# Residual and bias summed in DRAM ahead of time, and a norm that DMA turns instead of TensorE

## The chip, the cores and the metric

The kernel runs on all eight cores of one Trainium2 chip; each core computes one of eight sequences with the same program, and the cores exchange nothing. The metric is device time in microseconds of the slowest core. The kernel before takes 2079.31 us (median of 3 runs, 2078.56 to 2081.32).

## The reference

A causal attention layer over x (2048 tokens, 1024 wide, 16 heads, scores multiplied by a table of relative positions) is followed by a feed-forward stage of two layers. What matters here, per core:

```
x1   = layernorm(softmax(mask(q k^T * a_k) / 8) v @ Wo + bo + x)      # no gain, no offset
for l in 0, 1:
    h  = shift_token(x1);  q, k, v = split(h @ wqkv)                  # second half of the columns
    x2 = x1 + local_attention(rotary(l2norm(q)), ..., v) @ wo         # one token later
    h  = shift_token(x2)
    h  = (h - mean) / sqrt(var + 1e-5) * ln_g + ln_b
    a, g = split(h @ w1 + b1);  x1 = x2 + (a * gelu(g)) @ w2 + b2
out  = layernorm(x1)
```

The kernel was written to match this with one final norm over the second layer's output.

## The kernel before, in words

Five engine programs are written out by one list of tasks, `TIMELINE`, sorted by a hand-made due time (`put(at, kind, n, ...)`). Every engine walks the same list and emits its own instructions for the kinds it knows, so the due times set the order on TensorE (PE), VectorE (DVE), ScalarE (ACT), GpSimd (POOL) and SyncE (SP, which only issues DMAs). Each engine is in order: an instruction that waits holds all behind it.

Three stages follow each other.

- Dense attention, `D0` onward, some 75 to 560 us of the profile: 8 pairs of heads, 36 units of scores each (`U`, `X`), with the projections of the next pair woven in (`DQ`, `DK`, `DV`). GpSimd loads each pair's weights (`gpsimd_load`, L1368, from `wqk`), multiplies the causal mask in (`gpsimd_tri`, L1405) and issues 82 casting copies of the feed-forward weights from DRAM to DRAM (`gpsimd_precast`, L1435). All these DMAs stand in GpSimd's one queue (q0); SyncE's are in q1. At the very start GpSimd issues the loads of the transposed input, `xB` (L1383), in four pieces: projection block b waits for piece b.
- The passage from 520 to 740 us. The output projection `OP` has 16 chunks of 128 tokens (`tensor_out`, L708). VectorE adds each to a residual chunk, and the first norm follows (`L1S`, `L1R`, `L1N`, `L1A`, stored by `L1O`). The residual is loaded by `sync_residual` (L1562) into X[0], X[1], X[2] and four buffers S3 (`sync_stage`); then GpSimd adds the bias bo onto it with an accumulating DMA (`gpsimd_bias_rows`, L1422). Between the chunks runs the local attention of block 0 (`V`, `QK`, `NR`, `S`, `AV`, `WO`), which needs chunks 0 to 3 only.
- The blocks: 2 layers of 4 blocks of 512 tokens, n = 0 to 7. Feed-forward of block n (`F`, 65 slots: 43 of L858 into the hidden, 22 of L879 back out) is interleaved with the local attention of block n+1. The last slots of the attention work are `WO` and then the norm: `XS` makes the half shifted by one token by DMA, `ST` its statistics, `RS` the root on ScalarE, `AP` (`vector_apply`, L1131) subtracts and scales, `TN` turns the 512x1024 rows in eight groups of four 128x128 f32 transposes on TensorE (L741), and ScalarE takes each out of PSUM with gain and offset (`scalar_normed`, L1324) into HN. The feed-forward of the next block starts when HN is complete. In VectorE's list `WR` for the first half of the columns (L1162, adding the finished feed-forward output from PSUM to X) stands right behind `AP`, and TensorE's second half (slot 54 of 65) may not overwrite those banks before it.

Feed-forward weights come through a ring of ten buffers (`sync_ffn_weights`, L1650), issued by SyncE nine slots ahead. `TD` (L1672) is the one existing transposing DMA: it turns a bf16 copy of x from DRAM for the next block's projections.

Of the kernel before, what the change touches and what calls it, by code (L numbers as in the profile page):

```python
# [38 lines left out]
def prepack(inputs):  # L39
# [49 lines left out]
    for l in (0, 1):  # L89
# [19 lines left out]
        for s, u in enumerate(FSLOTS):  # L109
# [33 lines left out]
class Sig:  # L143
# [134 lines left out]
def timeline():  # L278
# [64 lines left out]
    for ch in range(12):  # L343
        put(D0 + 4 * NU + 30 + 8 * ch if ch < 6 else start + 28.3 + 0.6 * (ch - 6), "AB", 0, ch)
    for j in range(4):
        put(start + 25, "LDS", 0, 12 + j)
        put(start + 34.3 + 0.6 * j, "AB", 0, 12 + j)
    for ch in range(16):
        for dh in range(2):
            g = 2 * ch + dh  # L350
# [7 lines left out]
        put(at + 0.2, "L1S", 0, ch)
        put(at + 1.5, "L1R", 0, ch)
        put(at + 2.3, "L1N", 0, ch)  # L360
        put(at + 3.0, "L1A", 0, ch)
        put(at + 4.2, "L1O", 0, ch)
    put(start - 3, "ONES", 0)
    put(start + 57.2, "LDB", 0)
    put(3 * PHASE + 2, "LDB", 4)
    for n in range(8):
# [7 lines left out]
        put(base - 8 if n else D0 + 7 * NU + 1, "TRIG", n)  # L374
# [23 lines left out]
        for i in range(4):  # L398
# [1396 lines left out]
```

## Time and profile before

| | us |
|---|---|
| median of 3 runs | 2079.31 |
| the profiled execution's own time | 2085.1 |
| its span, slowest core (core 3) | 2083.6 |
| spans of the eight cores | 2072.0 to 2083.6 |
| TensorE busy | 1852.9 (89%) |
| VectorE busy | 895.7 (43%) |
| ScalarE busy | 996.6 (48%) |
| GpSimd busy | 584.8 (28%) |
| DMA queue q1 (SyncE), share of 16 engines | 39.0% |
| DMA queue q0 (GpSimd), share of 16 engines | 28.7% |

A share of busy time is an average over the three stages. In the blocks TensorE is busy in nearly every slice; in the first third it is not, and there the DMA engines are. The rows further down are from the trace of core 3. "busy before [x <- y]" on a row is idle time of that engine and what ended it.

### The profile page before, as it was taken

The page shows a single profiled execution, that of the slowest core. Times are in us where ns is not written, and L with a number is a line of the kernel's source. Part 1 is how long each engine was busy: PE and PEld are TensorE (multiplying, and loading weights), DVE is VectorE, ACT ScalarE, POOL GpSimd, SP SyncE. Part 2 cuts the span into 40 slices and gives each one's busy share as a digit, 9 for nine tenths or more (in the row PEclk, how much of TensorE's full clock was granted, in tenths as well). Part 3 has the DMA queues.
Part 4 walks back from the last instruction along what each step waited for, and adds up shares of the span by engine and source line. Part 5 has one row for each costly group of instructions (what it writes and reads, how often), then busy time and mean ns, then how long its engine had stood idle before and what let it go on. Part 6 is the DMA issues. An engine that isn't in the chain of part 4 may idle for free.

```text
span 2083.6 us, 29950 instructions; the slowest of 8 cores (2072.0 to 2083.6 us)
## 1 busy us (share of the span) xinstructions
PE 1852.9 (89%) x9112; PEld 777.1 (37%) x9112; DVE 895.7 (43%) x1488; ACT 996.6 (48%) x1191; POOL 584.8 (28%) x617
## 2 busy tenths in 40 slices
PE   6899998487977589999999999999999999999996
PEld 2333332122322233443443344344344344434442
DVE  2444433243455534515435343552544533545322
ACT  0477777388653237327525623723633561472310
POOL 4334333343133033124214312221312422331100
PEclk9999999798897899999999999999999999999998
DMA  9389999999647874454765766677568456634752
GB/s 132 61 112 104 110 127 133 130 135 124 121 132 182 198 186 117 140 194 138 174 195 155 171 190 181 151 210 225 144 173 235 139 157 195 204 97 129 207 153 98
DMA packets 148348, 320.79 MB, mean 154 GB/s; under 512 B 45442, under 2 KB 50306, under 8 KB 145252
## 3 DMA queue, kind: packets, MB, share of 16 engines
q1 hardware_dynamic: 134724, 239.56, 39.0%
q0 software_dynamic: 13472, 79.31, 28.7%
q8 instruction: 82, 1.34, 0.3%
q14 instruction: 70, 0.57, 0.1%
HBM read 340.43 MB, written 74.98 MB: 199 GB/s over the span
## 4 chain that ended last, share of the span: by engine, by line
PE 69%; ACT 10%; issue 7%; DVE 6%; DMA 3%; another core or an unknown queue 2%; SPq 1%; POOL 1%; ACTq 0%; DVEq 0%; POOLq 0%
PE PS L858 21%; PE PS L879 15%; PE PS L654 6%; PE PS L768 5%; PE PS L593 4%; PE PS L635 3%; PE PS L814 3%; PE PS L829 2%; PE PS L757 2%; PE PS L589 2%; ACT M L1194 2%; PE PS L796 2%; ACT M L1203 2%; PE PS L741 1%
## 5 line engine op out<-in xcount | busy, mean ns | idle before, releaser
L858 PE MATMUL PS<-M 128*128 128x512 bf16 (+1 forms) x2752 | 653.0, 382 | 4.0 <-ACT M L1344 2.2
L858 PEld LDWEIGHTS PS<-M 128*128 128x128 bf16 (+1 forms) x2752 | 260.5, 99 | 316.7 <-issue 40.0
L1194 ACT ACTIVATE M<-PS,DS 128x1024 bf16<-128x1024 f32 (+1 forms) x288 | 297.3, 1064 | 134.7 <-DVE PS L956 74.6
L879 PE MATMUL PS<-M 128*128 128x512 bf16 (+1 forms) x1408 | 331.9, 380 | 0.0
L1146 DVE SCALAR_TENSOR_TENSOR M<-PS,COL,M 128x512 bf16<-128x512 f32 (+1 forms) x176 | 130.5, 748 | 269.6 <-PE PS L858 145.8
L1529 POOL TENSOR_TENSOR M<-M,MSK 128x256 bf16<-128x256 bf16 (+1 forms) x152 | 141.1, 928 | 327.4 <-ACT M L1312 327.4
L1312 ACT ACTIVATE M<-PS,LMX 128x1024 bf16<-128x1024 f32 (+3 forms) x152 | 158.8, 1045 | 141.1 <-PE PS L796 135.4
L879 PEld LDWEIGHTS PS<-M 128*128 128x128 bf16 (+1 forms) x1408 | 137.2, 98 | 168.9 <-issue 28.2
L654 PE MATMUL PS<-M 128*128 128x512 bf16 (+3 forms) x640 | 169.0, 368 | 32.8 <-POOL M L1415 30.3
L593 PE MATMUL PS<-M 128*128 128x512 bf16 x512 | 144.8, 393 | 24.9 <-DMA M<-xB 19.3
L1513 POOL TENSOR_TENSOR M<-M 128x512 bf16<-128x512 bf16 x64 | 70.6, 1103 | 326.4 <-DVE M L1066 260.2
L635 PE MATMUL PS<-M 64*128 64x512 bf16 (+7 forms) x880 | 113.8, 310 | 45.5 <-ACT M L1194 44.5
L1344 ACT ACTIVATE M<-PS,COL 128x512 f32<-128x512 f32 (+1 forms) x176 | 114.0, 684 | 83.3 <-PE PS L858 82.1
L1540 POOL TENSOR_TENSOR M<-M 128x1024 f32<-128x1024 f32 x32 | 74.2, 2348 | 273.0 <-DVE M L1137 240.4
L768 PE MATMUL PS<-M 128*128 128x512 bf16 x512 | 122.5, 382 | 16.4 <-DVE M L1077 14.7
L1162 DVE TENSOR_TENSOR M<-M,PS 128x512 f32<-128x512 f32 x64 | 41.8, 689 | 187.1 <-PE PS L879 187.1
L956 DVE TENSOR_TENSOR PS<-PS,GNT 128x288 f32<-128x288 f32 (+1 forms) x96 | 53.0, 553 | 125.7 <-PE PS L635 125.2
L1066 DVE CAST M<-PS 128x512 bf16<-128x512 f32 x64 | 44.3, 692 | 144.7 <-PE PS L768 144.7
L635 PEld LDWEIGHTS PS<-M 64*128 64x128 bf16 x880 | 34.0, 94 | 164.0 <-issue 163.8
L1332 ACT ACTIVATE M<-PS,COL 128x512 bf16<-128x512 f32 x64 | 49.6, 778 | 90.3 <-PE PS L741 90.1
L654 PEld LDWEIGHTS PS<-M 128*128 128x128 bf16 x640 | 51.3, 100 | 106.2 <-issue 72.4
L796 PE MATMUL PS<-M 64*128 64x512 bf16 (+1 forms) x448 | 57.8, 305 | 37.1 <-ACT M L1312 37.1
(114 smaller groups left out, 2099.5 us busy)
## 6 DMA issues: line engine op xcount, KB each, us to landing
M<-wfB SPq DMA_DIRECT2D x520, 256.0 KB, 3.3
wfB<-wfH POOLq DMA_DIRECT2D x64, 512.0 KB, 27.1
M<-wlB SPq DMA_DIRECT2D x64, 512.0 KB, 5.4
wlB<-wlH POOLq DMA_DIRECT2D x16, 512.0 KB, 17.5
M<-boH POOLq DMA_DIRECT2D x16, 512.0 KB, 15.3
M<-TrigH SPq DMA_DIRECT2D x8, 1024.0 KB, 7.3
x1spill<-M SPq DMA_DIRECT2D x16, 512.0 KB, 4.2
xmid<-M SPq DMA_DIRECT2D x16, 512.0 KB, 5.6
```

The source lines that it names most:

```text
L593: mm = e.matmul(k.gbank(g), w, v.XB[:, c, 512 * t.i:512 * t.i + 512], start=c == 0, stop=c == 7)
L635: mm = e.matmul(s[:, 512 * h + lo:512 * h + hi], v.K[p % 2][rows, 128 * piece.c:128 * piece.c + 128], q[rows, at:at + hi - lo], start=True ...
L654: mm = e.matmul(k.bank(2, h)[:, piece.q:piece.q + piece.hi - piece.lo], v.V[p // 4][:, piece.c, p % 4, 64 * h:64 * h + 128], v.A[:, n % 7, ...
L768: mm = e.matmul(k.gbank(g), w[:, c, side, :], v.HT[:, c, :], start=c == 0, stop=c == 7)
L796: mm = e.matmul(k.bank(2, h)[:, part.lo:part.hi], v.KR[rows, t.i, key:key + 128], v.Q[rows, t.i, part.lo:part.hi], start=True, stop=True)
L858: mm = e.matmul(out, w[:, c, 0:rows], v.HN[n % 2][:, c, :], start=c == 0, stop=c == 7)
L879: mm = e.matmul(k.bank(i // 2, i % 2), v.MC[0:rows, kk, 128 * i:128 * i + 128], w[0:rows, kk % 2, :], start=kk == 0, stop=kk == 21)
L1146: e.scalar_tensor_tensor(v.MC[0:rows, kk, :], k.bank(in_bank(u) // 2, in_bank(u) % 2)[0:rows, :], k.COL[0:rows, n // 4, kk:kk + 1], v.G[kk ...
L1194: e.activation(v.A[:, n % 7, :, lo:512], s[:, :, lo:512], AF.Exp, bias=v.bias[p % 2][:, u.qt:u.qt + 1]).then_inc(*k.s.prob.tick(n))
L1312: e.activation(a[:, :, lo:hi], k.ps[2][:, :].rearrange("p (h t) -> p h t", h=2)[:, :, lo:hi], AF.Exp, bias=k.LMX[:, 4 + l:5 + l], scale=8. ...
L1344: e.activation(v.G[kk % 2][lo:hi, :], k.bank(in_bank(u) // 2, in_bank(u) % 2)[lo:hi, :], AF.Gelu, bias=k.COL[lo:hi, n // 4, 22 + kk:23 + k ...
L1529: e.tensor_tensor(a, a, mask, op=ALU.mult).then_inc(*k.s.smask.tick(q))
```

## The change

Two things are moved and one is computed otherwise.

1. Residual plus bias. A new DRAM tensor `xbo` is filled with x by four copies of 2 MB issued by SyncE (`XC`), and GpSimd adds bo onto it in DRAM by 16 accumulating DMAs (`AB`, now at due times from `D0 + 70` to `D0 + 145`). All residual loads read `xbo`, and the first of them waits for all 16. GpSimd no longer adds bias rows in SBUF.
2. The passage. Output chunks 6 to 12 are due earlier and further apart, chunks 13 to 15 behind `WO` of block 0. The norm of 13 to 15 stands behind `AP` of block 0.
3. The block norm. `AP` is four scalar_tensor_tensor instructions per chunk instead of two tensor_scalar (gain and offset rows in a new buffer GB, loaded by SyncE, `LDG`), writes bf16 rows, and `TN` is two transposing DMAs per chunk from SBUF to SBUF, issued by SyncE. TensorE's transposes and ScalarE's evictions for `TN` are gone (256 transposes and 64 activations).

```diff
+LATE_STAGE = 25
+LAST_NORM = 65
@@ timeline()
-    for ch in range(12):
-        put(D0 + 4 * NU + 30 + 8 * ch if ch < 6 else start + 28.3 + 0.6 * (ch - 6), "AB", 0, ch)
-    for j in range(4):
-        put(start + 25, "LDS", 0, 12 + j)
-        put(start + 34.3 + 0.6 * j, "AB", 0, 12 + j)
+    for b in range(4):
+        put(D0 + 12 + 8 * b, "XC", 0, b)
+    for ch in range(16):
+        put(D0 + 70 + 5 * ch, "AB", 0, ch)
+    for j in range(3):
+        put(start + LATE_STAGE, "LDS", 0, 12 + j)
+    put(ended + 0.3, "LDS", 0, 15)
...
-            else:
-                at = start + 33 + g - 12
+            elif ch < 13:
+                at = start + 30 + 1.25 * (g - 12)
+            else:
+                at = start + 52 + 0.9 * (g - 26)
...
-        put(base - 8 if n else D0 + 7 * NU + 1, "TRIG", n)
+        put(base - 4 if n else D0 + 7 * NU + 1, "TRIG", n)
...
-            put(base + 56.3 + 0.4 * i, "AP", n, i)
-            put(base + 57.9 + 0.1 * i, "B2", n, i)
+            put(base + 56.3 + 0.6 * i, "AP", n, i)
+            put(base + 57.0 + 0.6 * i, "TN", n, i)
+            put(base + 57.9 + 0.1 * i if n else 4.5 + 0.1 * i, "B2", n, i)
...
-        for d in range(8):
-            put(base + 59.4 + 0.7 * d, "TN", n, d)
+        put(base + 25, "LDG", n)
@@ vector_apply
-    e.tensor_scalar(v.XN[:, t.i, :], k.X[t.n % 3][:, t.i, 0:512], mu, rs, op0=ALU.subtract,
-                    op1=ALU.mult).then_inc(*k.s.ap.tick(t.n, t.i, 0))
-    e.tensor_scalar(v.XS[:, t.i, :], v.XS[:, t.i, :], mu, rs, op0=ALU.subtract,
-                    op1=ALU.mult).then_inc(*k.s.ap.tick(t.n, t.i))
+    for h in range(2):
+        e.scalar_tensor_tensor(scaled[h], halves[h], mu, v.GB[:, 0, h, :], op0=ALU.subtract,
+                               op1=ALU.mult).then_inc(*k.s.scaled.tick(t.n, t.i, h))
+    for h in range(2):
+        e.wait_ge(*k.s.scaled.at(t.n, t.i, h))
+        done = (t.n, t.i) if h else (t.n, t.i, "first")
+        e.scalar_tensor_tensor(v.HB[:, t.i, 512 * h:512 * h + 512], scaled[h], rs, v.GB[:, 1, h, :], op0=ALU.mult,
+                               op1=ALU.add).then_inc(*k.s.ap.tick(*done))
@@ gpsimd_bias_rows
-    e.dma_start(out=x_chunk(k, v, ch), in_=k.boH, accum_op=ALU.add).then_inc(*done.tick(ch))
+    if ch % 4 == 0:
+        e.wait_ge(*(k.s.ld_xp0, k.s.ld_xp1, k.s.ld_xp2, k.s.ld_xp3)[ch // 4].at())
+    e.dma_start(out=k.xbo[128 * ch:128 * ch + 128, :], in_=k.boH, accum_op=ALU.add,
+                max_dma_last_dim=4096).then_inc(*k.s.ld_xc.tick(ch))
@@ new
+def sync_residual_copy(k, e, b):
+    e.dma_start(out=k.xbo[512 * b:512 * b + 512, :], in_=k.xN[512 * b:512 * b + 512, :]
+                ).then_inc(*(k.s.ld_xp0, k.s.ld_xp1, k.s.ld_xp2, k.s.ld_xp3)[b].tick())
+def sync_normed(k, e, v, n, i):
...
+    e.wait_ge(*k.s.ap.at(n, i))
+    for h in range(2):
+        done = (n, i) if h else (n, i, "first")
+        e.dma_start_transpose(out=v.HN[n % 2][:, 4 * h:4 * h + 4, 128 * i:128 * i + 128],
+                              in_=v.HB[:, i, 512 * h:512 * h + 512]).then_inc(*k.s.ld_hn.tick(*done))
@@ sync_residual
     if half == 0:
+        e.wait_ge(*k.s.ld_xc.at(15))
         e.wait_ge(*k.s.ctxd.at(4 * NU - 1))
-        e.dma_start(out=k.X[0], in_=k.xN[0:512].rearrange("(i p) f -> p i f", p=128)
+        e.dma_start(out=k.X[0], in_=k.xbo[0:512].rearrange("(i p) f -> p i f", p=128)
```

Two places of the new order matter. The first is SyncE at the start of the program, before the change (wlB0 is the bf16 copy of a layer's local weights, xN is x in DRAM):

```order
L1558 DMA ROW<-rowH1 128x128
L1559 DMA EYE<-EyeH 128x128
L1565 DMA M<-xN 128x4x1024 [waits s_ctxd]
L1567 DMA M<-xN 128x2x1024
L1595 DMA M<-TrigH 128x2048 [waits s_made]
```

and after it:

```order
L1552 DMA ROW<-rowH1 128x128
L1553 DMA EYE<-EyeH 128x128
L1557 DMA xbo<-xN 32x16384 x4
L1565 DMA M<-xbo 128x4x1024 [waits ld_xc,s_ctxd]
L1567 DMA M<-xbo 128x2x1024
L1600 DMA M<-TrigH 128x2048 [waits s_made]
```

The four copies have due times inside the dense stage, but nothing ahead of them on SyncE waits, so they are issued right behind the small tables.

The second is VectorE at the end of the local attention of a block, here block 4, before the change (STL and MVL are statistics, RSL the reciprocal root; L1162 is `WR`):

```order
L1128 BN_AGGR MVL<-STL 128x2 [waits s_stat]
L1135 TENSOR_SCALAR M<-M,MVL,RSL 128x512 [waits s_rs]
L1137 TENSOR_SCALAR M<-M,MVL,RSL 128x512
L1135 TENSOR_SCALAR M<-M,MVL,RSL 128x512
L1137 TENSOR_SCALAR M<-M,MVL,RSL 128x512
...
L1162 TENSOR_TENSOR M<-M,PS0 128x512 [waits s_b2,ld_lr,s_w2m]
```

and after it (L1176 is `WR`):

```order
L1133 BN_AGGR MVL<-STL 128x2 [waits s_stat]
L1146 SCALAR_TENSOR_TENSOR M<-M,MVL 128x512 [waits s_rs,ld_gb]
L1146 SCALAR_TENSOR_TENSOR M<-M,MVL 128x512
L1151 SCALAR_TENSOR_TENSOR M<-M,RSL 128x512 [waits s_scaled] x2
...
L1146 SCALAR_TENSOR_TENSOR M<-M,MVL 128x512 [waits s_ap]
L1146 SCALAR_TENSOR_TENSOR M<-M,MVL 128x512
L1151 SCALAR_TENSOR_TENSOR M<-M,RSL 128x512 [waits s_scaled] x2
L1176 TENSOR_TENSOR M<-M,PS0 128x512 [waits s_b2,ld_lr,s_w2m]
```

Eight instructions of the norm stood ahead of the first `WR`, and sixteen stand there now; its place behind them is the same.

## Rows read from the trace of the kernel before

**Rows 1.** The page: busy share of the 16 DMA engines in 40 equal slices of the span, in tenths.

```profile
DMA  9389999999647874454765766677568456634752
```

**Rows 2.** Timeline of TensorE, first 60 us: start us, us, engine, line, op, tiles, count [idle before <- releaser].

```profile
19.25 6.45 PE L593 MATMUL PS<-M 128*128 128x512 bf16 x16 [19.25 <-DMA M<-xB]
...
53.30 3.62 PE L593 MATMUL PS<-M 128*128 128x512 bf16 x16
```

**Rows 3.** The line of the `xB` loads: issue times, then time to landing.

```profile
L1383 POOL DMA_DIRECT2D M<-xB x4: 873/882/913, 2.3 to 5.5; - x4
...
DMA to landing us min/median/max: 16.8/30.9/40.7
```

**Rows 4.** DMA queues, 10 to 50 us: packets, MB written, share of the 16 engines.

```profile
q0 software_dynamic: 4630, 5.79, 99.5%
```

**Rows 5.** DMA queues, 200 to 240 us, with casting copies alone.

```profile
q0 software_dynamic: 360, 4.62, 104.4%
```

**Rows 6.** DMA queues, 310 to 357 us, casting copies beside the residual load.

```profile
q0 software_dynamic: 426, 4.90, 88.7%
q1 hardware_dynamic: 365, 1.50, 13.0%
```

**Rows 7.** Stretches: busy us (instructions) of PE, PEld, DVE, ACT, POOL; clock; DMA share; GB/s.

```profile
600.00:615.00 15.00, 8.22 (x27) 2.53 (x26) 9.75 (x14) 6.37 (x10) 6.51 (x6) 0.89 0.83 246
...
648.00:652.00 4.00, 0.00 (x0) 0.00 (x0) 0.00 (x0) 0.00 (x0) 0.00 (x0) 0.71 1.07 210
```

**Rows 8.** Waits, 340 to 400 us: engine, line <- releaser: us, times, longest.

```profile
POOL M L1432 <- DMA M<-xN: 38.7, 1, 38.7
...
PE PS L654 <- POOL M L1415: 28.4, 2, 28.0
```

**Rows 9.** The last load of `wqk`: issue on GpSimd, then time to landing.

```profile
398.65 0.90 POOL L1372 DMA_DIRECT2D M<-wqk  x1
...
DMA to landing us min/median/max: 17.6/17.6/17.6
```

**Rows 10.** Timeline of TensorE: the first matmul that reads those weights.

```profile
450.03 0.60 PE L593 MATMUL PS<-M 128*128 128x512 bf16 x2
```

**Rows 11.** Timeline of VectorE, end of block 3's norm: first normalising instruction, first `WR`.

```profile
1228.68 0.55 DVE L1135 TENSOR_SCALAR M<-M,MVL,RSL 128x512 f32<-128x512 f32 x1 [2.07 <-ACT RSL L1321]
...
1233.95 2.61 DVE L1162 TENSOR_TENSOR M<-M,PS 128x512 f32<-128x512 f32 x4 [1.52 <-PE PS L879]
```

**Rows 12.** Timeline of VectorE: two scalar_tensor_tensor lines from SBUF in a row.

```profile
624.04 0.75 DVE L1082 SCALAR_TENSOR_TENSOR M<-M,COL 128x512 f32<-128x512 f32 x1
624.71 1.29 DVE L1091 SCALAR_TENSOR_TENSOR M<-M 128x512 bf16<-128x512 f32 x2
```

**Rows 13.** Timeline of TensorE in the same block: second transpose group, slot 54, next feed-forward.

```profile
1235.69 0.66 PE L741 MATMUL PS<-EYE,M 128*128 128x128 f32 x4
1236.19 1.03 PE L879 MATMUL PS<-M 128*128 128x512 bf16 x4
...
1258.63 3.63 PE L858 MATMUL PS<-M 128*128 128x512 bf16 x16
```

**Rows 14.** Timeline of TensorE behind an idle time of 7 us.

```profile
653.87 4.89 PE L721 MATMUL PS<-M 128*128 128x512 bf16 x16 [7.15 <-DVE M L1043]
```

**Rows 15.** Timelines of VectorE and TensorE in the passage.

```profile
653.03 1.28 DVE L1043 TENSOR_TENSOR M<-M,PS 128x512 f32<-128x512 f32 x2 [10.88 <-DMA M<-boH]
...
655.98 1.29 DVE L1043 TENSOR_TENSOR M<-M,PS 128x512 f32<-128x512 f32 x2
...
696.08 1.41 DVE L1119 TENSOR_TENSOR M<-M,PS 128x512 f32<-128x512 f32 x2
...
736.76 3.57 PE L757 MATMUL PS<-M 128*128 128x512 bf16 x8 [10.10 <-DMA M<-wlB]
```

**Rows 16.** The line of the existing transposing DMA: issue ns min/median/max, then landing.

```profile
L1672 SPq DMA_TRANSPOSE M<-xb x28: 1217/1272/10883, 720.9 to 1696.7; - x28
...
DMA to landing us min/median/max: 3.4/5.1/16.0
```

More of the change, by code:

```diff
@@ L132, in prepack @@
             np.concatenate([qs[l], ks[l]]).reshape(1, 128), (128, 128)).astype(f32).copy()
+        sh[f"gbH{l}"] = np.broadcast_to(
+            np.concatenate([lg[l], lb[l]]).reshape(1, 2048), (128, 2048)).astype(f32).copy()
         sh[f"b2H{l}"] = np.broadcast_to(b2[l].reshape(1, 1024), (128, 1024)).astype(f32).copy()
@@ L354, in timeline @@
                 at = D0 + 7 * NU + 22 + 2 * (g - 8)
+            elif ch < 13:
+                at = start + 30 + 1.25 * (g - 12)
             else:
-                at = start + 33 + g - 12
+                at = start + 52 + 0.9 * (g - 26)
             put(at, "OP", 0, ch, dh)
[L358 to L362, printed above, removed]
+        if ch < 13:
+            for kind, step in (("L1S", 0.2), ("L1R", 1.5), ("L1N", 2.3), ("L1A", 3.0), ("L1O", 4.2)):
+                put(at + step, kind, 0, ch)
+        else:
+            for kind, step in (("L1S", -6.8), ("L1R", 0.2), ("L1N", 0.3), ("L1A", 0.4), ("L1O", 0.5)):
+                put(start + LAST_NORM + step + 0.2 * (ch - 13), kind, 0, ch)
     put(start - 3, "ONES", 0)
-    put(start + 57.2, "LDB", 0)
+    put(start + LAST_NORM + 2, "LDB", 0)
     put(3 * PHASE + 2, "LDB", 4)
@@ L543, in local_views @@
     v.RI = [k.at(199696 + 2048 * j, 512, F32) for j in range(2)]
-    v.XN = k.at(186384, 2048, F32).rearrange("p (i t) -> p i t", i=4)
+    v.GB = k.at(186384, 2048, F32).rearrange("p (s h t) -> p s h t", s=2, h=2)
+    v.HB = k.at(155664, 4096, BF16).rearrange("p (i t) -> p i t", i=4)
+    v.TF = [k.at(163856 + 2048 * j, 512, F32) for j in range(2)]
     v.XS = k.at(194576, 2048, F32).rearrange("p (i t) -> p i t", i=4)
@@ L1597, in sync_program @@
             sync_turned(k, e, v, t.n, t.i)
+        elif t.kind == "TN":
+            sync_normed(k, e, v, t.n, t.i)
+        elif t.kind == "LDG":
+            e.wait_ge(*k.s.qn.at(t.n, 7))
+            e.dma_start(out=v.GB.rearrange("p s h t -> p (s h t)"), in_=k.gbH[t.n // 4]).then_inc(*k.s.ld_gb.tick(t.n))
         elif t.kind == "XS":
@@ L1617, in sync_stage @@
         e.wait_ge(*k.s.prob.at(NG - 1))
-    e.dma_start(out=v.S3[ch - 12], in_=k.xN[128 * ch:128 * ch + 128, :]
+    e.dma_start(out=v.S3[ch - 12], in_=k.xbo[128 * ch:128 * ch + 128, :]
                 ).then_inc(*(k.s.ld_s0, k.s.ld_s1, k.s.ld_s2, k.s.ld_s3)[ch - 12].tick(ch))
@@ L1674, in sync_turned @@
                           ).then_inc(*k.s.ld_ht.tick(n, i))
+def sync_normed(k, e, v, n, i):
+    if n == 0 and i == 0:
+        e.wait_ge(*k.s.st_s0.at(12))
+        e.wait_ge(*k.s.op.at(31))
+    elif n == 1 and i == 0:
+        e.wait_ge(*k.s.st_s1.at(13))
+        e.wait_ge(*k.s.st_s2.at(14))
+    elif i == 0:
+        e.wait_ge(*k.s.fm.at(n - 2, 42))
+    e.wait_ge(*k.s.ap.at(n, i))
[3 more added lines that the diff above has]
+                              in_=v.HB[:, i, 512 * h:512 * h + 512]).then_inc(*k.s.ld_hn.tick(*done))
 def sync_shift(k, e, v, t):
```

88 lines of the change are left out of this document (37 added, 51 removed), and 6 rows, old and new, of the table DMA_SIGNALS.

## The prediction

> **What bounds the kernel now.** I read the busy slices of the page first, then the waits stage by stage, then the timelines around each place that the change touches. The DMA engines are at nine tenths in nearly every slice of the first quarter and far lower later [rows 1]. So three stages have three limits. At the start TensorE waits 19.3 us for the first piece of the input, and after that it has each piece just in time [rows 2]. In the dense stage the DMA engines are full: the casting copies alone write 4.62 MB in 40 us, so they read 9.24 MB, 346 GB/s both ways together [rows 5]. When the residual load joins them, q0 falls to 4.90 MB in 47 us and q1 gets 1.50 MB: three times 4.90 plus 1.50 is again about 345 GB/s [rows 6]. More traffic does not run beside this, it queues. There is one long stall: GpSimd waits 38.7 us for that residual load before it may add the bias, the causal mask stands behind it on GpSimd, and TensorE loses 28.0 us [rows 8]. In the blocks TensorE is full, and the question is what VectorE does just ahead of `WR`.
>
> **The start: four copies (+34 us).** SyncE has nothing to wait for, so the copies of 8.39 MB go out as soon as its ten small tables are issued, while the input pieces are loading: the last is issued at 5.5 us, lands 40.7 us later, at 46.2 [rows 3], and is read at 53.3 [rows 2], a cover of 7.1 us. The copies cost between 34 us (8.39 MB at the 246 GB/s of the plain residual load in SBUF) [rows 7] and 48 us (16.8 MB read and written at 346 GB/s) [rows 5]. How the two queues share is the point. With the residual load in q1, the trace shows 365 packets there beside 426 in q0 in the same 47 us [rows 6], nearly one for one. The input's packets are small (5.79 MB in 4630, 1.25 KB each) [rows 4]; the copies' rows are 16384 elements long in the instruction, so each of their packets is far larger. Then the input waits for nearly the whole copy: 46.2 + (34 to 48) - 53.3 = +27 to +41; I take +34. If q1 had to give way the cost would be 0 to 5.
> The Trainium skill (DMA: Bandwidth & Descriptors, Queues, rings and completion order) says that each DMA engine takes turns between its queues packet by packet. The packet counts agree. By that rule this term is the full copy; by a fair share of bytes it would be less only if the copy outlasted the input, so the sum changes by some us at most.
>
> **The dense stage (+13 us).** The 28.0 us stall goes, since GpSimd waits only for copies long landed. What is late next are the weights of the next head pair: q0 now carries 16 accumulations ahead of or among its loads, into a queue that is full. Before, the last `wqk` load is issued at 398.7 and lands at 416.2 [rows 9]; its first reader runs at 450.0 [rows 10], which without the stall is 422.0. Ahead of it were one accumulation and the residual load of 3.1 MB; now there are 16, and the residual load waits for them, which takes some 6 us out. One accumulation costs between 2.5 us (0.52 MB at 210 GB/s, the bias rows into SBUF with nothing beside them) [rows 7] and 4.5 us (1.57 MB read, read and written at 346 GB/s). So the load lands at 416.2 + 15 x (2.5 to 4.5) - 6 = 447.7 to 477.7, and TensorE stalls 26 to 56 us for it, in place of 28: -2 to +28. At 3.5 us: 462.7, 40.7 of stall, +13. If the DMA engines had room after all, the term would be -28.
> The Trainium skill (HBM Reference, the specification of bandwidth) gives about 358 GB/s for one core of a pair. It says the same as the 345 of two stretches, and the upper price would be 4.4 us in place of 4.5.
>
> **The passage (-12 us).** VectorE waited 10.9 us for the bias rows before chunk 6 [rows 15]; gone. Of its work before the last add of block 0 (ends 697.5, [rows 15]) the chunks 13, 14 and half of 15 move behind it. A chunk is two adds and two statistics, 2.95 us from one to the next (653.03 to 655.98) [rows 15]: 7.4 us. So the last add comes 18.3 us sooner. From there to the first projection of block 1 were 39.3 us (736.76, waiting for its weights, queued on SyncE behind the last store of the first norm) [rows 15]. That tail grows by the slower apply, 16 x 0.67 instead of the 3.75 us worked out for the blocks below, 7.0 us, less 1 us for adds no longer between. Net -12; bounds -20 (the tail hides the apply) and -4 (the three late norms cost their 5 us on the tail too, and the weights land late in a busy queue). The eight transposes of block 0 cost nothing more: TensorE waits there anyway.
>
> **The blocks (+20 us).** TensorE loses eight groups of four transposes per block, each 0.50 us to its neighbour's start [rows 13]: 4.0 us. VectorE's first normalising instruction starts at 1228.68; the first `WR` starts at 1233.95 after 1.52 us idle, so the eight instructions took 3.75 us, 0.47 each [rows 11]. Now 16 scalar_tensor_tensor stand between. From SBUF with f32 out the next starts 0.67 us later, and two with bf16 out take 1.29 us [rows 12]: 16 x 0.67 = 10.7, so `WR` starts at 1239.4, takes 0.65 (2.61 for four), and slot 54 starts at 1240.2, where it was at 1236.19 [rows 13]. Six of the eight transpose groups stood behind that point: -3.0. `WR` frees a bank every 0.65 us where TensorE spends two matmuls, half of 1.03: +0.5. So the next block, at 1258.63 before [rows 13], starts 1.5 us later. TensorE now idles 5.8 us before slot 54; behind an idle 7.2 us the 16 matmuls took 4.89 us [rows 14] where 16 usually take 3.62 [rows 2]: +1.3 at the lower clock. So +2.8 per block, for the seven norms beside a feed-forward +20. Bounds: 0.61 apart and no loss of clock, +0.6 (4 in all); 0.75 apart, no overlap, and twice the clock loss, +5.4 (38). ScalarE's 64 evictions go, at nothing: it is idle there. The transposing DMAs wait on SyncE for each `AP`, with weight loads behind; the ring is nine slots, some 15 us, ahead, and the last turned rows should land at 1239.4 + 2.5 (two issues) + 6 = 1248, 10 us before they are read [rows 16]. GpSimd's b2 rows start 7 us later, wanted a block later.
>
> **Sum.** 34 + 13 - 12 + 20 = +55 on the profiled execution's own 2085.1 us (span 2083.6), which gives 2140. The median of the runs is 5.8 us lower, so 2079.3 + 55 = 2134.
>
> **Rivals.**
> - *The copies give way* (start +5), the rest as above: 2134 - 29 = 2105. For it: q0 was faster than q1 per MB in [rows 6]. Against: not per packet.
> - *The stall just goes.* The copies give way, and the DMA engines have room for the accumulations: -28 in the dense stage, +5, -12, and the lower +4 in the blocks: 2079 - 31 = 2048. This ends faster than before. It decides from the point where an accumulation costs under 2.4 us and q0 still takes its weights within 60 us. For it: the stall of 28.0 us is real. Against: the 345 GB/s in both stretches.
> - *The transposes are late.* The line's worst issue took 10.9 us and its worst landing 16.0 [rows 16]. With both, the last rows arrive at 1239.4 + 10.9 + 16 = 1266, 6 us behind need (1258.63 + 1.5), seven times: 2134 + 42 = 2176. Against: the medians are 1.3 and 5.1.
> - *The apply hides.* The new instructions start 0.47 us apart, as the old ones did: `WR` at 1236.2, slot 54 0.7 us later than before, a block -1.8 instead of +2.8: 2134 - 32 = 2102. Against: no row with two tensor operands is that fast.
>
> **Chances.** The forecast 0.50, copies give way 0.18, stall just goes 0.14, transposes late 0.10, apply hides 0.08. Differences within 0.2%, some 4 us, can't be told from no change. Faster by more: 0.14 and the tail of the mixed cases, 0.17; no difference 0.03; slower 0.80. The likeliest case's own range, with its terms not all at one end, is 2110 to 2163. For 8 in 10 I go from 2086, which takes in copies that give way and a hidden apply but leaves out most of the faster case, to 2172, short of late transposes.
>
> **What would show it.** Right: the third and fourth block of projections start 30 us late behind `xB`; DMA still full to 550 us, and a wait of TensorE or its loads on `wqk` in the dense stage with no wait on GpSimd's mask; VectorE's add of chunk 6 without its 10.9 us; in each block 4 to 6 us idle before slot 54, ended by `WR`, and blocks some 3 us longer. Wrong: input pieces on time; dense stage ending 28 us sooner; idle before the first matmul of a feed-forward, ended by a transposing DMA; or no idle at slot 54.

## The result, and the profile after

The kernel after takes 2204.27 us (median of 4 runs) where the kernel before takes 2080.26 us: a ratio of 1.0594, 95% interval 1.0573 to 1.0614. The forecast was 2134 us, in a range of 2086 to 2172. The sign was right; of +124 us only +55 was foreseen. (In some executions the cores of one die show a lower granted clock and take longer, one of these four among them; ratios and the medians in the experiments leave them out, and in runs 6 and 7, where cores 4 to 7 stand slightly lower in every execution, the blocks are compared on cores 0 to 3.) The profiled execution took 2202.19 us with a span of 2200.7 us, against 2085.1 and 2083.6 before: +117.1 in both.

Page of the kernel after: the span, then busy tenths and granted clock in 40 slices. The DMA row answers to [rows 1].

```profile
span 2200.7 us, 29328 instructions; the slowest of 8 cores (2187.3 to 2200.7 us)
...
PE   0789887655786828989999998998999988999896
...
PEclk9999999878998969999999999999999999999998
DMA  9749999999995574646656566587576665834852
```

The first slice of TensorE is empty, and slices 8 to 10 fall to 6, 5 and 5. The DMA engines are at nine tenths from slice 4 up to slice 12; before it was up to slice 10. The waits of TensorE name the causes.

Waits of TensorE in the kernel after (line <- releaser: us, times, longest):

```profile
PE PS L604 <- DMA M<-wqk: 62.3, 3, 36.0
PE PS L604 <- DMA M<-xB: 61.6, 1, 61.6
...
PE PS L884 <- DVE M L1176: 37.4, 7, 5.8
...
PE PS L863 <- DMA M<-M: 32.9, 1, 32.9
...
PE PS L762 <- DMA M<-wlB: 15.1, 2, 13.2
PE PS L600 <- DMA M<-wvP: 8.3, 1, 8.3
```

Four marks on TensorE's timeline cut a run into stages: the first matmul of the dense scores, the first projection of block 0 (`V`, L757 before, L762 after), the same of block 1, and the end. The table has the median over the eight cores of each stage, so that no single core decides; the differences add up to that of the spans within 1 us.

| stage, us | before | after | difference | forecast |
|---|---|---|---|---|
| start, to the first scores | 67.9 | 120.2 | +52.3 | +34 |
| dense stage, to the first projection of block 0 | 506.1 | 542.0 | +35.9 | +13 |
| passage, from there to that of block 1 | 159.3 | 163.7 | +4.4 | -12 |
| blocks, to the end | 1343.9 | 1368.6 | +24.7 | +20 |
| span | 2077.7 | 2194.0 | +116.3 | +55 |

The blocks came out near what was worked out. The start, the dense stage and the passage each cost 16 to 23 us more.

**The start.** TensorE after, first 110 us (start, us, line, count, idle before and releaser); it answers to [rows 2]:

```profile
61.62 5.61 PE L604 MATMUL PS<-M 128*128 128x512 bf16 x16 [61.62 <-DMA M<-xB]
75.55 8.92 PE L600 MATMUL PS<-M 128*128 128x512 bf16 x32 [8.32 <-DMA M<-wvP]
84.31 3.62 PE L604 MATMUL PS<-M 128*128 128x512 bf16 x15
...
105.11 3.62 PE L604 MATMUL PS<-M 128*128 128x512 bf16 x15
```

DMA queues after, 20 to 30 us (packets, MB written, share of 16 engines):

```profile
q1 hardware_dynamic: 41, 1.70, 100.8%
q0 software_dynamic: 42, 0.04, 4.5%
```

The line of the `xB` loads after answers to [rows 3]:

```profile
L1383 POOL DMA_DIRECT2D M<-xB x4: 873/880/907, 2.3 to 5.5; - x4
...
DMA to landing us min/median/max: 59.2/80.9/89.5
```

In these 10 us the two queues moved 41 and 42 packets, one for one. A packet of q1 has 41 KB in the mean: 26 of the 41 are rows of 64 KB, the other 15 are of 4 bytes. Those of q0 have 1 KB. So the input nearly stands still while the copies run, and the first piece is hit just as the last one is: it lands 42 us late, the last 49 us. TensorE then waits once more, 8.3 us for wvP, weights that stand between the input pieces in q0 (7.7 to 13.6 us on the eight cores). It waits for no further piece of the input on any core.

**The blocks.** VectorE after at the end of block 3's norm, which answers to [rows 11]:

```profile
1330.61 1.41 DVE L1146 SCALAR_TENSOR_TENSOR M<-M,MVL 128x512 f32<-128x512 f32 x2 [2.49 <-ACT RSL L1333]
...
1341.22 2.47 DVE L1176 TENSOR_TENSOR M<-M,PS 128x512 f32<-128x512 f32 x4
```

TensorE in the same block, against [rows 13]:

```profile
1329.83 6.72 PE L884 MATMUL PS<-M 128*128 128x512 bf16 x27
1342.04 21.67 PE L884 MATMUL PS<-M 128*128 128x512 bf16 x86 [5.49 <-DVE M L1176]
1363.64 2.55 PE L863 MATMUL PS<-M 128*128 128x512 bf16 x11
```

Stretches around this idle time (busy us and instructions of PE, PEld, DVE, ACT, POOL; then the granted clock, DMA share, GB/s):

```profile
1329.00:1336.00 7.00, 7.00 (x31) 2.78 (x29) 5.39 (x9) 0.98 (x3) 0.00 (x0) 1.00 0.26 72
1336.00:1342.00 6.00, 0.55 (x2) 0.09 (x1) 6.00 (x10) 0.00 (x0) 0.56 (x1) 0.74 0.63 136
1342.00:1348.00 6.00, 5.81 (x19) 2.36 (x21) 1.69 (x3) 0.00 (x0) 6.00 (x3) 0.69 0.71 110
1348.00:1354.00 6.00, 6.00 (x30) 2.70 (x29) 0.00 (x0) 0.00 (x0) 2.71 (x2) 1.00 0.98 349
```

The sixteen instructions took 10.6 us (10.7 foreseen). `WR` follows at once, and TensorE idles 5.5 us before slot 54 (5.8 foreseen). The clock stands at 0.74 and 0.69 during and just after the gap, which costs six microseconds at 0.69 some 1.9 us (1.3 foreseen). The period of this block, from one feed-forward to the next, is 1363.64 - 1185.96 = 177.7 us, where it was 174.2: +3.5 against +2.8 foreseen. The seven waits of L884 are 37.4 us in all.

**The transposing DMAs** are no problem in the blocks. Their line after, against [rows 16]:

```profile
L1699 SPq DMA_TRANSPOSE M<-M x64: 1188/1254/1558, 794.0 to 2046.6; - x64
...
DMA to landing us min/median/max: 2.4/2.5/6.3
```

The worst issue is 1.6 us, not 10.9, the worst landing 6.3 us, not 16.0. Only the first feed-forward waits for them, where TensorE has no other work.

### The profile page after: what moved, and what is told of

It is laid out like the page before. It is cut to its first block, busy times and chain, and to the rows that moved or that the text cites. A ratio compares the mean times of both kernels' runs of the same rounds, so it can differ in the third digit from the quotient of the medians.

```text
span 2200.7 us, 29328 instructions; the slowest of 8 cores (2187.3 to 2200.7 us)
## 1 busy us (share of the span) xinstructions
PE 1820.1 (83%) x8682; PEld 749.1 (34%) x8856; DVE 949.9 (43%) x1552; ACT 946.9 (43%) x1127; POOL 584.8 (27%) x617
## 4 chain that ended last, share of the span: by engine, by line
PE 61%; ACT 11%; DVE 9%; issue 9%; another core or an unknown queue 6%; SPq 1%; DMA 1%; POOL 0%; DVEq 0%; ACTq 0%; POOLq 0%
PE PS L863 21%; PE PS L884 10%; PE PS L665 5%; PE PS L773 5%; PE PS L604 3%; PE PS L646 3%; PE PS L819 3%; PE PS L762 3%; ACT M L1208 2%; PE PS L834 2%; PE PS L600 2%; PE PS L801 2%; ACT M L1217 2%; ACT M L1324 1%
## 5 line engine op out<-in xcount | busy, mean ns | idle before, releaser
L884 PE MATMUL PS<-M 128*128 128x512 bf16 (+1 forms) x1381 | 334.6, 391 | 39.0 <-DVE M L1176 37.4
L884 PEld LDWEIGHTS PS<-M 128*128 128x128 bf16 (+1 forms) x1408 | 139.5, 100 | 229.1 <-issue 84.9
L1507 POOL TENSOR_TENSOR M<-M 128x512 bf16<-128x512 bf16 x64 | 70.5, 1102 | 297.1 <-DVE M L1071 229.6
L1344 ACT ACTIVATE M<-PS,COL 128x512 f32<-128x512 f32 (+1 forms) x176 | 113.9, 684 | 81.6 <-PE PS L863 80.5
L1293 ACT CAST M<-PS 128x512 bf16<-128x512 f32 x32 | 18.5, 584 | 215.7 <-PE PS L762 215.7
L1176 DVE TENSOR_TENSOR M<-M,PS 128x512 f32<-128x512 f32 x64 | 40.7, 685 | 162.4 <-PE PS L884 162.4
L604 PEld LDWEIGHTS PS<-M 128*128 128x128 bf16 x512 | 41.7, 99 | 187.3 <-issue 157.3
L1401 POOL TENSOR_TENSOR M<-M 128x512 bf16<-128x512 bf16 x64 | 67.3, 1057 | 120.3 <-DVE M L908 84.5
L646 PEld LDWEIGHTS PS<-M 64*128 64x128 bf16 x880 | 34.2, 95 | 162.8 <-issue 162.6
```

The lines of the kernel that those rows point to most:

```text
L604: mm = e.matmul(k.gbank(g), w, v.XB[:, c, 512 * t.i:512 * t.i + 512], start=c == 0, stop=c == 7)
L646: mm = e.matmul(s[:, 512 * h + lo:512 * h + hi], v.K[p % 2][rows, 128 * piece.c:128 * piece.c + 128], q[rows, at:at + hi - lo], start=True ...
L884: mm = e.matmul(k.bank(i // 2, i % 2), v.MC[0:rows, kk, 128 * i:128 * i + 128], w[0:rows, kk % 2, :], start=kk == 0, stop=kk == 21)
L1344: e.activation(v.G[kk % 2][lo:hi, :], k.bank(in_bank(u) // 2, in_bank(u) % 2)[lo:hi, :], AF.Gelu, bias=k.COL[lo:hi, n // 4, 22 + kk:23 + k ...
```

## The experiments

What each theory expects was written before its run. Stages are medians over the eight cores of the profiled execution, as above; the last column is the median time of the runs. On cores 0 to 3 alone the blocks of runs 6 and 7 are 1368.4 and 1366.6 us, where the kernel after has 1368.6.

| run | start | dense | passage | blocks | waits on wqk | us |
|---|---|---|---|---|---|---|
| before | 67.9 | 506.1 | 159.3 | 1343.9 | 0 | 2080.3 |
| after | 120.2 | 542.0 | 163.7 | 1368.6 | 61.4 | 2203.5 |
| 1 no sum in DRAM | 67.5 | 474.1 | 161.1 | 1368.0 | 0 | 2080.4 |
| 2 no additions | 120.7 | 473.3 | 162.8 | 1367.7 | 0 | 2134.7 |
| 3 copies after the input | 67.8 | 562.9 | 162.9 | 1368.2 | 80.5 | 2168.9 |
| 4 WR between | 121.0 | 547.3 | 161.6 | 1333.5 | 66.3 | 2172.7 |
| 5 before, bias later | 68.0 | 492.1 | 157.6 | 1344.1 | 0 | 2070.6 |
| 6 small copy packets | 88.6 | 543.7 | 160.1 | 1371.3 | 61.9 | 2186.9 |
| 7 weights ahead | 121.9 | 545.8 | 151.3 | 1373.2 | 64.2 | 2207.5 |
| 8 all gains | 68.0 | 493.9 | 163.7 | 1329.9 | 0 | 2066.5 |
| 9 before, new norm | 68.4 | 505.3 | 168.9 | 1328.6 | 0 | 2081.1 |
| 10 casts spread | 121.6 | 532.4 | 189.1 | 1369.2 | 46.0 | 2222.2 |
| 11 tuned | 67.7 | 474.8 | 159.5 | 1327.3 | 0 | 2036.9 |
| 12 tuned again | 67.6 | 473.9 | 154.6 | 1319.9 | 0 | 2021.0 |

### 1. Without the sum in DRAM

```diff
-        put(D0 + 12 + 8 * b, "XC", 0, b)
-        put(D0 + 70 + 5 * ch, "AB", 0, ch)
-        e.wait_ge(*k.s.ld_xc.at(15))
-        ... in_=k.xbo[...]
+        ... in_=k.xN[...]
```

> The kernel after without the four copies and without the 16 accumulations: the residual is loaded from x itself, so bo is left out of the result. Theory A (the three losses add up: copies at the start, accumulations ahead of the weights, and the 28 us stall of before is gone for good): first scores back at 68 us (from 119.8), no wait on wqk in the dense stage, 2204 - 52 - 36 - 28 = 2088 us. Theory B (the DMA engines bound the dense stage, so what the stall of before cost comes back as a wait for weights): 2204 - 52 - 36 = 2116 us, with about 28 us of waits on wqk left. The passage and the blocks stay as in the kernel after by both.

Measured: 2080.4 us, ratio 0.9991 (0.9963 to 1.0020). Waits of TensorE in this run:

```profile
PE PS L884 <- DVE M L1176: 36.7, 7, 5.5
...
PE PS L863 <- DMA M<-M: 29.0, 1, 29.0
PE PS L604 <- DMA M<-xB: 18.7, 1, 18.7
```

There is no row for wqk and none for the mask: theory A. The start is back, and the dense stage is 32.0 us shorter than before. So the 28 us stall of [rows 8] does not come back as a wait for weights. This run leaves out the 16 bias loads as well, which could be why; run 11 has them all and settles it. The blocks lose 24.1 us against before with no sum in DRAM at all; that loss belongs to the norm alone.

### 2. The copies, without the additions

```diff
-        put(D0 + 70 + 5 * ch, "AB", 0, ch)
```

(The residual load waits for the four copies instead.)

> The kernel after with its copies but without the 16 accumulations (bo is left out of the result). Theory A (the accumulations alone make the weights late): the start stays at 119.8 us, the 62 us of waits on wqk go, 2204 - 62 = 2142 us. Theory B (the copies at the start have pushed the casting copies back, and the backlog of these makes the weights late): waits on wqk stay at 40 us or more, 2180 us or more.

Measured: 2134.7 us, ratio 1.0232 (1.0175 to 1.0288), and no wait on wqk. Theory A. The dense stage takes 473.3 us, 68.7 less than after: 4.3 us for each of the 16 accumulations, close to the full price of the upper bound (4.5) and with nothing hidden. The start is not better (120.7), as it is paid by the copies alone.

### 3. The copies held until the input has landed

```diff
         if t.kind == "XC":
+            if t.i == 0:
+                e.wait_ge(*k.s.ld_xb3.at())
```

> The kernel after, the copies on SyncE held until the last piece of the input has landed (about 46 us). Theory A (the start's loss is a matter of order; the DMA engines can take the copies later): first scores at 68 us, waits on wqk as in the kernel after, 2204 - 52 = 2152 us. Theory B (the bytes are paid wherever they go, since the queue of the dense stage is full): first scores at 68 us too, but up to 48 us more of waits on wqk, 2180 to 2200 us.

Measured: 2168.9 us, ratio 1.0396 (1.0337 to 1.0456), between the two. The start is whole again, and the dense stage grows by 20.9 us, of which 19.1 are more waits on wqk. So 20.9 of the 52.3 us are paid again later, and the rest is gained. That the queue had room for part of the copies before its first weights were late is the likely reading (the first wait on wqk ends at 334.7 us on the slowest core); no run isolates it.

### 4. WR between the second and third chunk

```diff
-            put(base + 56.3 + 0.6 * i, "AP", n, i)
-            put(base + 57.0 + 0.6 * i, "TN", n, i)
+            put(base + 56.3 + 0.6 * i + (3.5 if i > 1 else 0), "AP", n, i)
+            put(base + 57.0 + 0.6 * i + (3.5 if i > 1 else 0), "TN", n, i)
```

> The kernel after with WR between the second and the third chunk of the norm on VectorE, instead of behind all four. Theory A (the blocks lose only because TensorE waits for WR): the 5.3 us idle before slot 54 falls to under 1 us in all seven blocks, a block's period from 177.6 to 172.5 us, 2204 - 36 = 2168 us. Theory B (the turned rows of the last two chunks then come too late for the next feed-forward, or VectorE's other work behind them does): idle time appears before the first matmul of a feed-forward, ended by a transposing DMA, and the time stays over 2190 us.

Measured: 2172.7 us, ratio 1.0417 (1.0346 to 1.0487), 31 us less than after. VectorE in block 3:

```profile
1326.24 1.41 DVE L1151 SCALAR_TENSOR_TENSOR M<-M,RSL 128x512 bf16<-128x512 f32 x2
1327.57 2.48 DVE L1176 TENSOR_TENSOR M<-M,PS 128x512 f32<-128x512 f32 x4
1329.96 1.41 DVE L1146 SCALAR_TENSOR_TENSOR M<-M,MVL 128x512 f32<-128x512 f32 x2
```

TensorE there:

```profile
1328.40 20.38 PE L884 MATMUL PS<-M 128*128 128x512 bf16 x88 [0.20 <-DVE M L1176]
1348.71 3.63 PE L863 MATMUL PS<-M 128*128 128x512 bf16 x16
```

The gap is 0.2 us instead of 5.5, and the next feed-forward starts without a wait, though its last rows are normed behind `WR`. The blocks take 1333.5 us, 35.1 less than after and 10.4 less than before. Theory A: the place of one group of instructions turns the norm from a loss into a gain. The dense stage was 5 us longer in this run by its waits on wqk, which the edit does not touch.

### 5. The kernel before, with its bias rows later

```diff
-        put(D0 + 4 * NU + 30 + 8 * ch if ch < 6 else ..., "AB", 0, ch)
+        put(D0 + 5 * NU + 32 + 4 * ch if ch < 6 else ..., "AB", 0, ch)
```

> The kernel before with one line changed: the bias rows of chunks 0 to 5 are added 20 to 40 units of scores later, when the residual load has long landed (it landed at 396 us; the first addition would be issued at about 420 without the stall). Theory A (the 28.0 us stall is simply lost time, as the run without the DRAM sum had it): no long wait of TensorE on the mask, 2080 - 28 = 2052 us. Theory B (the stall is what keeps the last weights in time; in the run without the DRAM sum they were in time only because 16 bias loads were missing too): a wait on wqk of about 20 us in its place, 2070 to 2080 us.

Measured: 2070.6 us, ratio 0.9938 (0.9924 to 0.9953). Waits of TensorE:

```profile
PE PS L721 <- DVE M L1041: 15.9, 1, 15.9
PE PS L757 <- DMA M<-wlB: 11.1, 1, 11.1
```

The stall goes and half of it comes back, but not where theory B put it. The last bias rows were issued at 447.0 and landed 67.3 us later, at 514.3, behind casts in the full queue. VectorE's first addition of output chunks waits 22.2 us for them, and TensorE 15.9 us behind it. The move was in the right direction, and too far.

### 6. The copies in small packets

```diff
     e.dma_start(out=k.xbo[512 * b:512 * b + 512, :], in_=k.xN[512 * b:512 * b + 512, :],
+                max_dma_last_dim=1024
```

> The kernel after with its four copies cut into rows of 1024 elements (4 KB), as many bytes in 16 times as many packets. Theory A (the two queues take turns packet by packet, so a 64 KB packet of the copy goes with each 1.25 KB packet of the input): the first input piece lands far sooner than 61.6 us, by 35 to 45 us; the last still at 85 to 95 us, since all copies go ahead of it; the start costs some 42 us instead of 52, total 2194 us. Theory B (SyncE's queue simply goes first, whatever the size): the first piece lands at about 60 us again and the total stays at 2204 us.

Measured: 2186.9 us, ratio 1.0501 (1.0480 to 1.0522). DMA queues of this run, 20 to 30 us:

```profile
q0 software_dynamic: 480, 1.06, 68.2%
q1 hardware_dynamic: 482, 0.49, 29.6%
```

The packets of the copies came out at 1.0 KB, not at the 4 KB expected; q0's have 2.2 KB in the mean, and 382 of its 480 have 1 KB. TensorE at the start, on the slowest core:

```profile
19.87 5.15 PE L604 MATMUL PS<-M 128*128 128x512 bf16 x16 [19.87 <-DMA M<-xB]
...
44.03 5.02 PE L604 MATMUL PS<-M 128*128 128x512 bf16 x16 [9.52 <-DMA M<-xB]
...
63.42 5.56 PE L604 MATMUL PS<-M 128*128 128x512 bf16 x16 [7.42 <-DMA M<-xB]
...
81.82 4.90 PE L604 MATMUL PS<-M 128*128 128x512 bf16 x16 [5.93 <-DMA M<-xB]
```

Again one for one, 480 packets and 482, but now the input has two thirds of the engines' time. Its first piece is on time (19.9 us, 61.6 after, 19.3 before), and the start costs 20.7 us instead of 52.3. With the same bytes in the same two queues, the size of a packet decides how the engines' time is shared. That rules out theory B, and theory A's 42 us was too much, because now the last piece too lands before the copies have ended (at 81.6 us, 5.5 + 76.1, where after it was 95.0). One thing more changed with the size: SyncE spent up to 38.4 us in issuing one copy, where it spent 0.8 us after, so that the last copy was issued at 69.9 us and landed at 107.8. The first piece had two copies beside it and was on time by the size alone; for the last piece, later issue and smaller packets are not told apart. The rule of the Trainium skill that the prediction cited (DMA: Bandwidth & Descriptors, Queues, rings and completion order: turns packet by packet) agrees with both traces, 42 packets beside 41 and 480 beside 482.

### 7. The weights of block 1 ahead of the transposing DMAs

```diff
-        put(early + (22 if n else 0), "LDW", n, 0)
-        put(early + (52.5 if n else 0), "LDW", n, 1)
-        put(early + (52.6 if n else 0), "LDW", n, 2)
+        for j, at in ((0, 22), (1, 52.5), (2, 52.6)):
+            put(early + (0, FIRST_LOCAL + 56 - early, at)[min(n, 2)], "LDW", n, j)
```

> The kernel after with the first three weight loads of block 1 put ahead of the transposing DMAs of block 0 on SyncE (behind them they were issued at 822.5 us, behind the last store of the first norm). Theory A (after the first feed-forward has started, only these loads hold the first projection of block 1): its wait of 13.2 us falls to 0 to 3 us, 2204 - 11 = 2193 us. Theory B (the turned rows of x, issued at 810 to 816 us, are needed just as late, or the loads take their time from the transposes): the gain is under 4 us, 2200 us or more.

Measured: 2207.5 us, ratio 1.0592 (1.0574 to 1.0610), as the kernel after. In the passage the time from the first feed-forward to the first projection of block 1 falls from 18.6 to 6.7 us, as theory A has it. The passage gets shorter on both halves of the chip, by 12.3 us on cores 0 to 3 and by 12.1 on cores 4 to 7. The spans of cores 0 to 3 fall from a median of 2192.2 to 2182.9 us, but the blocks of cores 4 to 7 take 10.5 us more and give it back. So theory A's wait is shown and its 2193 us is not: what the edit is worth on the whole chip stays open.

### 8. All gains on the kernel before

Residual and bias in SBUF, and the edits of runs 4, 5 and 7.

> Residual and bias in SBUF as in the kernel before, bias rows of chunks 0 to 5 later as in the run of that name, those of 6 to 11 some 4 units sooner; output chunks 6 to 15 and their norms where before had them; the block norm by scalar_tensor_tensor and transposing DMAs with WR between its second and third chunk; the first weights of block 1 ahead. Theory A (the gains add: 28 us of stall, 11 us in the blocks as the run with WR between had against before, and 5 to 15 us in the passage): 2080 - 28 - 11 - 8 = 2033 us, range 2022 to 2045. Theory B (the stall comes back as a wait for weights or the passage takes back what it got, since SyncE's list is longer there): 2050 us or more.

Measured: 2066.5 us, ratio 0.9923 (0.9906 to 0.9939): neither. The gain in the blocks is whole (1329.9), the stall comes back as in run 5 (15.8 us behind the bias rows), and the passage is 163.7 us: the last add of block 0 stands where before had it, and the slower apply (10.7 us, 3.7 before) comes on its tail.

### 9. The new norm alone on the kernel before

The norm part of the change, with the order of run 4.

> The kernel before with the new block norm alone (scalar_tensor_tensor, transposing DMAs), WR between its second and third chunk; residual, bias and output chunks as before. Theory A (this part pays by itself: the blocks gain 3.1 + 7.8 us on the medians of the cores, as the run with WR between had against before, and the passage loses 6 to 9 us to the slower apply): 2083 - 11 + 7 = 2079 us, no difference. Theory B (the gain in the blocks holds and the passage is neutral): 2072 us.

Measured: 2081.1 us, ratio 0.9997 (0.9985 to 1.0008). Theory A in the time, with more of both than it said: blocks -15.3 us, passage +9.6 us. The VectorE work that the blocks can hide stands open in the passage, once.

### 10. Casting copies spread out

```diff
-        put(D0 + 10 + 3 * j, "PC", 0, j)
-        put(D0 + 10 + 3 * (41 + j), "PC", 1, j)
+        put(D0 + 10 + 3.4 * j, "PC", 0, j)
+        put(D0 + 10 + 3.4 * (41 + j), "PC", 1, j)
```

> The kernel after with its 82 casting copies spread over 3.4 units of scores each instead of 3.0; nothing else. Theory A (the three waits on wqk are the backlog of a full queue: 16 accumulations on top of casts that already fill it): with an eighth less of casts ahead of each load the waits fall from 61 us to 20 to 35 us, 2204 - 30 = 2174 us. Theory B (they come from accumulations that stand right ahead of the loads, whatever the casts do): 55 us or more of waits, 2200 us.

Measured: 2222.2 us, ratio 1.0681 (1.0646 to 1.0716). Waits of TensorE:

```profile
PE PS L604 <- DMA M<-wqk: 43.3, 3, 32.7
...
PE PS L773 <- DMA M<-wlB: 20.3, 3, 13.6
```

The waits on wqk fall by 15 us, half of what theory A said, so the casts are part of the backlog. But what is not cast in the dense stage is still in the queue in the passage, which grows by 25.4 us: before the last add of block 0, TensorE waits 25.4 us for wlB, the bf16 copies that these casts write, where it waited 0.2 us after (medians of the cores). Later work was not free work.

### 11 and 12. Residual in SBUF, tuned

The edits of runs 4 and 7, the output chunks and late norms of the kernel after, and bias rows placed by what runs 5 and 8 showed:

```diff
+        put(D0 + 5 * NU + (16, 18, 20, 22, 27, 30)[ch] if ch < 6 else start + (20 + 0.3 * (ch - 6) if ch < 12 else
+            34.3 + 0.6 * (ch - 12)), "AB", 0, ch)
```

> Residual and bias in SBUF; the bias rows of chunks 0 to 3 added at units 196 to 202 of the scores (they wait only for their own residual), 4 and 5 at 207 and 210, 6 to 11 some 8 units of the passage sooner than before; output chunks, late norms and block norm as in the kernel after, with WR between; the first ten feed-forward weight loads ahead of the transposing DMAs, the first weights of block 1 too, the store of chunk 12 behind the shifting DMAs. Theory A (dense stage near the 474 us of the run without the DRAM sum, passage 140 + 7, blocks 1330, start 68): 2025 to 2035 us. Theory B (the queue of casting copies makes the bias rows late wherever they stand, so that VectorE and then TensorE wait for them as in the run with the bias later): dense stage 490 us or more, 2045 us or more.

Measured: 2035.3 and 2038.5 us, ratio 0.9783 (0.9759 to 0.9807), at the upper end of theory A and a little above it, since the passage takes 159.5 us and not 147. The dense stage takes 474.8 us with all 16 bias loads in the kernel, so theory B of this run falls. The rows of chunks 0 to 5 land no quicker than in run 5 (49 to 56 us after their issue, 48 to 67 there, on the slowest cores); they are issued 24 to 36 us sooner, and the last is there at 467.7 us instead of 514.3.

Run 12 changes two due times more (bias rows of chunks 6 to 11 at `start + 17`, the stores of the output of blocks 4 to 6 six units later):

> The tuned kernel of the run before with two due times changed: the bias rows of chunks 6 to 11 are added 3 units sooner (VectorE waited 11.4 us for them at chunk 6), and the stores of the output of blocks 4 to 6 stand 6 units later on SyncE, behind the weight loads that TensorE waited 7.5 us for. Theory A (both waits hold the chain): chunk 6 is added some 5 us sooner, blocks 5 and 6 have no wait on wlB, 2037 - 8 = 2029 us. Theory B (the bias rows take their time in a queue that the next loads share, and what TensorE waits for in the passage is elsewhere): 2035 to 2038 us, with the waits moved.

Measured: 2021.0 us (five runs), ratio 0.9716 (0.9703 to 0.9730), 58 us faster than before on the same chip, and 8 less than theory A's 2029. Against run 11 the passage is 5 us shorter and the blocks 7, and no wait on wlB is left in the blocks; which of the two due times gave how much was not tried apart. Its page:

```profile
PE   6898998887958499999999999999999999999996
...
DMA  9389999999776756476565765868669557744952
```

## Why the prediction was right or wrong, step by step

**What bounds the kernel: right.** Full DMA engines at first, TensorE full in the blocks, VectorE ahead of `WR`. The rival that the DMA engines have room (2048) was rightly held to be unlikely.

**The start, +52.3 for +34: the step "46.2 + (34 to 48) - 53.3" failed.** Its mechanism, turns packet by packet so that the input waits for nearly the whole copy, is in the rows. Two things were off. The copy delays the last piece by 48.8 us (89.5 against 40.7 to landing), which is the upper end of the 34 to 48, where +34 stands for the middle, 41. The lower end, 246 GB/s, came from a load into SBUF; a copy between DRAM tensors reads and writes in a full stretch. And the sum asks for the wrong piece: I let only the last one be late, but the first is late too (61.6 against 19.3), and TensorE has all its work still to do from there. The last piece lands at 95.0 and is read at 105.1, so it has 10.1 us to spare and holds nobody. The first piece (42.3 us) and the 8.3 us for wvP, which the prediction does not name, are 50.6 of the 52.3. So "the third and fourth block of projections start 30 us late" should have been "the first is 42 us late and all behind it".

**The dense stage, +35.9 for +13: the price and the cover failed, the mechanism held.** The stall of GpSimd went and weights came late, as said, and TensorE waited for wqk. But it waited three times (10.7, 36.0 and 15.6 us), for 62 us and not 41: the last load, the only one that the prediction priced, cost 15.6 us, and the two loads before it, issued at 300 and 361 us among the accumulations, cost the rest. The load line of the kernel after shows how late the weights were; before, the longest was 33.8 us:

```profile
L1372 POOL DMA_DIRECT2D M<-wqk x8: 528/584/717, 1.6 to 430.3; - x8
...
DMA to landing us min/median/max: 5.0/43.8/106.3
```

I priced one accumulation at 3.5 us between 2.5 and 4.5; run 2 gives 4.3. The lower end was bias rows going to SBUF with nothing beside them; the accumulation in DRAM moves 1.57 MB in a full queue, so the fullest stretch [rows 5] was the row to take. The Trainium skill (HBM Reference, Specifications) gives about 358 GB/s per core; the estimate from it is 4.4 us, and the measured 4.3 agrees. At 4.3 the prediction's own sum would be 416.2 + 15 x 4.3 - 6 - 422.0 - 28 = +25, so the price is 12 of the 23 us missed. The rest is what it took off: the 6 us of the residual load, the 5.8 us between the landing (416.2) and the reader (422.0) and the sixteenth accumulation are 16 us, less 5 us because the stage gains 32.8 us without the stall (506.1 - 473.3) and not 28. Nothing of the 68.7 us of accumulations in run 2 was hidden.

**The passage, +4.4 for -12: two waits behind SyncE were missed.** In the medians of the cores the last add of block 0 comes 16.5 us sooner (18.3 foreseen), and `AP` takes 7.6 us more (7.0 foreseen). But `AP` starts 17.1 us behind that add, where it was 11.1. Ahead of it SyncE issues the DMAs that shift the rows. SyncE in the kernel after, there (start, us in issue):

```profile
764.42 4.21 SPq L1708 DMA_DIRECT2D M<-M  x1
768.69 0.94 SPq L1709 DMA_DIRECT2D M<-M  x1
...
772.32 1.64 SPq L1636 DMA_DIRECT2D x1spill<-M  x1
774.07 5.64 SPq L1708 DMA_DIRECT2D M<-M  x1
779.76 3.59 SPq L1709 DMA_DIRECT2D M<-M  x1
...
786.09 0.59 SPq L1722 DMA_DIRECT2D M<-M  x1
...
822.52 2.37 SPq L1657 DMA_DIRECT2D M<-wlB  x3
```

From the first of them to the last are 16.2 us before and 17.9 after, in the medians of the cores, and 15.6 to 17.0 in runs 1, 7, 9, 11 and 12: this chain has its own length, and adds that follow each other faster behind the same start do not shorten it. Its start came only 11.6 us sooner (99.9 against 111.5 us from the first projection), and that is what the passage gained where 18.3 were foreseen. What makes single issues of 4 to 6 us in it was not tried. The second wait is the last row: the weights of block 1 go out only behind eight transposing DMAs, ten feed-forward weights and the last stores, which costs the first projection 5.1 us more; run 7 takes 11.9 us out there. The medians of the parts, -11.6 + 1.7 + 7.6 + 5.1, come to +2.8, and the stage's own median is +4.4, as different cores lose most in different parts.

**The blocks, +24.7 for +20: near, by its terms.** 10.6 us for sixteen instructions (10.7), 5.5 us idle (5.8), six of eight transpose groups gone behind it, the clock 1.9 us (1.3). Run 4 shows that the place of `WR` was the whole loss: with the idle time gone the blocks take 35.1 us less, more than the 24.7 us lost.

**The rivals.** Late transposes: wrong, the worst landing is 6.3 us. A hidden apply: wrong as the change puts it, and what run 4 makes of it. Copies that give way: the reverse is true with packets of 64 KB, and half true with 1 KB (run 6).

**The sum.** Of the 61 us missed in spans, 18 are the start, 23 the dense stage, 16 the passage and 5 the blocks, within 1 us. All four terms erred to the same side. Twice I took the middle between two bounds where the fullest stretch was the true row, and twice I priced only the last transfer and its cover, when TensorE was held by earlier ones.

## What to carry to other kernels

In a queue that is full, price each added transfer at the rate of the fullest stretch, both ways counted, and grant no cover: 16 accumulations at 4.3 us cost 69 us. Look at every load in the queue and not only the last. Run 3 bounds this: the copies would be 48 us at that rate, and cost the dense stage 20.9 when they were issued early in it. A transfer issued "whenever" on an engine that has nothing to wait for goes out at once, and beside small packets its large ones take nearly everything; hold it back, or cut it. And when a vector step gets longer, look first at what stands behind it in that engine's list: moving `WR` between two chunks was worth 35 us in the blocks, where the same norm with `WR` behind it had lost 25.

## What the runs showed of the hardware that was not expected

- Two queues with 41 KB and 1 KB packets in the mean got 41 and 42 turns in 10 us, but 100.8% and 4.5% of the engines' time. With 1.0 KB and 2.2 KB in the mean it was 482 and 480 turns, and 29.6% and 68.2%.
- The same copy of 2 MB took SyncE at most 0.8 us to issue with its rows whole, and up to 38.4 us in packets of 1 KB (run 6).
- A transposing DMA from SBUF to SBUF of 128 x 512 bf16 landed in 2.5 us (64 of them, worst 6.3). Those from DRAM in [rows 16] take 5.1 us, and turn 256 x 512 each, twice as much; so no run shows that the place of the source matters. The issue takes SyncE 1.25 us each, as theirs does (1.27).
- Around 5.5 us of idle time the granted clock was 0.74, then 0.69 on the mean of 6 us of matmuls (0.50, that is 1.2 GHz, from 1342 to 1344 us, and 1.00, that is 2.4 GHz, from 1346), and back at 1.00 in the next 6 us. Before, at the same place without the idle time, it was 1.00 throughout.
- A copy of 8.39 MB inside DRAM cost the start 52 us when it was issued at 7 us, and the dense stage 21 us when it was issued at 45 us, though the engines were full in both stretches (shares of 0.99 from 20 to 50 us, and 1.02 from 45 to 100).
